# Lag sums copied by two engines and moved in five transfers, a small layer moved from TensorE to VectorE, and zero rows under the spread's matmuls

## What was changed

Three parts change.

1. Lag sums. Before, ScalarE copied all six banks, 0, 2, 4 first and the others between ring pieces; SP then issued eight transfers of parts (`lag_parts`) and the transfer of the coefficients (`lag_coef`) behind them. After, ScalarE copies 0, 2, 4 and VectorE 1, 3, 5. SP issues three transfers, each with the high and the low part, once 0, 1, 2, 3 are there, and then the coefficients. GpSimd issues the other two on its own queue.
2. The gate. Before, the second layer was 18 matmuls against `w_2T` behind unit (5, 1). After, the pooled vector is broadcast over columns, so the first layer's result stands on all 96 partitions; batch norm, the product with `w_2` and its sum are on VectorE, the sigmoid on ScalarE.
3. The spread. `sel` and `taps_t` have 128 partitions instead of 9; GpSimd clears both, and the matmuls take all 128 rows.

```diff
-PARTS = [("H", 1, 0, 3, 0, 1), ("H", 1, 1, 0, 1, 2), ("H", 0, 1, 2, 0, 2), ("H", 0, 5, 3, 2, 1),
-         ("L", 1, 2, 3, 0, 1), ("L", 1, 3, 0, 1, 2), ("L", 0, 3, 2, 0, 2), ("L", 0, 4, 0, 2, 1)]
+PAIRS = [(1, 0, 3, 0, 1), (1, 1, 0, 1, 2), (0, 1, 2, 0, 2)]
+SINGLES = [("H", 0, 5, 3, 2), ("L", 0, 4, 0, 2)]
...
-PE_STATS = {..., (4, 1): "hidden", (5, 1): "dynamic", (6, 1): "turned", (7, 0): "spread"}
+PE_STATS = {..., (4, 1): "hidden", (6, 1): "turned", (7, 0): "spread"}
...
 # SP
-            sp.wait_ge(act_did, at(ACT_STEPS, "acc5"))
-            for kind, dx, load, slot, chunk, n in PARTS:
-                sp.dma_start(parts[kind][chunk * CHUNK:(chunk + n) * CHUNK, dx, :],
-                             acc_sb[slot * CHUNK:(slot + n) * CHUNK, load, :]).then_inc(parts_moved, 16)
+            sp.wait_ge(act_did, at(ACT_STEPS, "acc2"))
+            sp.wait_ge(dve_did, at(DVE_STEPS, "acc3"))
+            for dx, load, slot, chunk, n in PAIRS:
+                sp.dma_start(parts_room[chunk * CHUNK:(chunk + n) * CHUNK, :, dx, :],
+                             acc_sb[slot * CHUNK:(slot + n) * CHUNK, load:load + 3:2, :]).then_inc(parts_moved, 16)
             sp.dma_start(lag_coef[:, :, :], coef_dram).then_inc(coef_loaded, 16)
...
 # GpSimd
+            pool.wait_ge(act_did, at(ACT_STEPS, "acc4"))
+            pool.wait_ge(dve_did, at(DVE_STEPS, "acc5"))
+            for kind, dx, load, slot, chunk in SINGLES:
+                pool.dma_start(parts[kind][chunk * CHUNK:(chunk + 1) * CHUNK, dx, :],
+                               acc_sb[slot * CHUNK:(slot + 1) * CHUNK, load, :]).then_inc(parts_moved_late, 16)
...
+            nc.gpsimd.memset(taps_t[:, :], 0.0).then_inc(spread_zeros, 1)
+            nc.gpsimd.memset(sel[:, :], 0.0).then_inc(spread_zeros, 1)
...
 # TensorE
-                    step(nc.tensor.matmul(bank(6)[0:RED, 0:1], w_1T[:, :], gm1[:, 6:7], start=True, stop=True))
-                elif part == "dynamic":
-                    for t in range(TAPS):
-                        ins = nc.tensor.matmul(bank(4)[0:C, t:t + 1], w_2T[:, t, :], hid[:, :], start=True, stop=True)
+                    step(nc.tensor.matmul(bank(6)[0:C, 0:RED], pooled[:, :], w_1T[:, :], start=True, stop=True))
...
 # VectorE
-            dve.wait_ge(act_did, at(ACT_STEPS, "acc5"))
+            for k in (1, 3, 5):
+                step(nc.vector.tensor_copy(acc_sb[:, k, :], bank(k)[:, 0:LAGN]))
+            act("acc2")
...
+                    step(nc.vector.tensor_tensor(gated[:, :, :], w_2[:, :, :],
+                                                 hid[:, :].unsqueeze(1).to_broadcast([C, TAPS, RED]), ALU.mult))
+                    step(nc.vector.reduce_sum(dyn[:, :], gated[:, :, :], AX))
...
 # ScalarE
             for k in (0, 2, 4):
                 take_sums(k)
-            ring_piece(0)
-            for k in (1, 3):
-                take_sums(k)
-            ring_piece(1)
-            take_sums(5)
-            for j in range(2, RING_FIRST):
-                ring_piece(j)
-            for j in range(RING_FIRST, RING_EARLY):
+            for j in range(RING_EARLY):
                 ring_piece(j)
```

More of the change, by code:

```diff
@@ L65, in held @@
             if name[0] in kinds and int(name.split()[1]) == dx]
-PARTS = [("H", 1, 0, 3, 0, 1), ("H", 1, 1, 0, 1, 2), ("H", 0, 1, 2, 0, 2), ("H", 0, 5, 3, 2, 1),
-         ("L", 1, 2, 3, 0, 1), ("L", 1, 3, 0, 1, 2), ("L", 0, 3, 2, 0, 2), ("L", 0, 4, 0, 2, 1)]
-for _kind, _dx, _load, _slot, _chunk, _n in PARTS:
+PAIRS = [(1, 0, 3, 0, 1), (1, 1, 0, 1, 2), (0, 1, 2, 0, 2)]
+SINGLES = [("H", 0, 5, 3, 2), ("L", 0, 4, 0, 2)]
+for _dx, _load, _slot, _chunk, _n in PAIRS:
     for _i in range(_n):
-        assert LOADS[_load][2][_slot + _i] == f"{_kind}{_chunk + _i} {_dx}"
+        assert LOADS[_load][2][_slot + _i] == f"H{_chunk + _i} {_dx}"
+        assert LOADS[_load + 2][2][_slot + _i] == f"L{_chunk + _i} {_dx}"
+for _kind, _dx, _load, _slot, _chunk in SINGLES:
+    assert LOADS[_load][2][_slot] == f"{_kind}{_chunk} {_dx}"
 MIRROR = [(dx, k) for dx in range(3) for k in range(NLOADS) if held(k, -dx, "L")]
@@ L232, in edge_rows_out @@
     return first, (q + 1) * CU * U - 2 + 2 * (q == CHUNKS - 1)
-PE_STATS = {(0, 1): "v_quad", (1, 1): "x1_squares", (2, 1): "means1", (4, 1): "hidden", (5, 1): "dynamic",
-            (6, 1): "turned", (7, 0): "spread"}
-DVE_STATS = {(0, 1): "v_quad", (1, 1): "x1_squares", (2, 1): "scale", (5, 1): "dynamic", (6, 1): "turned",
+PE_STATS = {(0, 1): "v_quad", (1, 1): "x1_squares", (2, 1): "means1", (4, 1): "hidden", (6, 1): "turned",
+            (7, 0): "spread"}
+DVE_STATS = {(0, 1): "v_quad", (1, 1): "x1_squares", (2, 1): "scale", (4, 1): "hidden", (5, 1): "dynamic", (6, 1): "turned",
              (7, 0): "spread", (7, 1): "bands"}
-ACT_STATS = {2: "std1", 4: "gate"}
+ACT_STATS = {2: "std1", 5: "gate"}
 TAP_LAGS = [(LAGS.index((dx, dy)), (1 - dy) * 3 + 1 - dx) for dx, dy in ((0, 0), (0, 1), (1, -1), (1, 0), (1, 1))]
@@ L314 @@
             + [f"lag_v{k}" for k in range(3)] + ["ring_squares", "dots_t", "lags_turned", "dots_v0", "dots_v1", "logits", "dots_v2", "v_x"]
-            + ["attn_proj", "x1_total", "mean_row", "v_quad", "x1_squares", "means1", "hidden", "dynamic",
+            + ["attn_proj", "x1_total", "mean_row", "v_quad", "x1_squares", "means1", "hidden",
                "taps_turned", "bias_row", "spread"])
@@ L320 @@
               "counts", "rect_rows_turned"]
-             + ["direct2", "direct1", "direct0", "lags0", "lags1", "lags2"] + ["lag_w1", "lag_w3", "lag_w5"]
+             + ["acc1", "acc3", "acc5", "direct2", "direct1", "direct0", "lags0", "lags1", "lags2"] + ["lag_w1", "lag_w3", "lag_w5"]
              + [f"lag_dots{d}" for d in range(NL)]
@@ L326 @@
              + [f"dots_v{k}" for k in range(3)] + ["v_lags_a", "v_lags_b", "v_lags_c", "v_lags_d", "v_lags", "v_dots", "v_quad"]
-             + ["squares1", "mean1", "meansq1", "var1", "vareps1", "rstd1", "channel1", "pooled", "dyn_b2",
+             + ["squares1", "mean1", "meansq1", "var1", "vareps1", "rstd1", "channel1", "pooled", "hidden_scaled", "hidden_shifted",
+                "gated", "dyn", "dyn_b2",
                 "taps1", "taps1_res", "mean1_neg", "bias1", "bias_diag", "taps_turned", "bias_row"]
              + ["spread0", "spread1", "spread2"])
-ACT_STEPS = (["std0", "folded_v", "acc0", "acc2", "acc4", "ring0", "squares0", "acc1", "acc3", "ring1", "squares1",
-              "acc5", "ring2", "squares2", "ring3", "squares3", "ring4", "squares4"]
+ACT_STEPS = (["std0", "folded_v", "acc0", "acc2", "acc4"]
+             + [f"{name}{j}" for j in range(RING_EARLY) for name in ("ring", "squares")]
              + ["lag_w0", "lag_w2", "lag_w4", "lag_w6"]
@@ L338, in at, with build @@
     return steps.index(name) + 1
-def build(nc, x, x_units, x_tiles, x_first, x_blocks, x_bottom, x_edge, x_cols, qkv_wT, dw_t, lag_t, dw_rep, dw_v, proj_wT, w1T, bn, w2T, b2, bias,
+def build(nc, x, x_units, x_tiles, x_first, x_blocks, x_bottom, x_edge, x_cols, qkv_wT, dw_t, lag_t, dw_rep, dw_v, proj_wT, w1T, bn, w2, b2, bias,
           const, select, out, out_edges):
@@ L366, in build @@
         v_dw = sb("v_dw", [C, TAPS])
-        bn_in = sb("bn_in", [RED, 4])
-        bn_sb = sb("bn_scale_shift", [RED, 4])
+        bn_in = sb("bn_in", [C, 4, RED])
+        bn_sb = sb("bn_scale_shift", [C, 4, RED])
         taps = sb("taps", [C + TAPS, 3 * C])[C:C + TAPS, :]
@@ L401, in build @@
         gm1 = sb("gm1", [C, 8])
-        hid = sb("hid", [RED, 1])
+        hid = sb("hid", [C, RED])
         v_stage = ExitStack()
@@ L439, in build @@
         after_stage = ExitStack()
-        w_2T = sb("w_2T", [RED, TAPS, C], stack=after_stage)
+        w_2 = sb("w_2", [C, TAPS, RED], stack=after_stage)
+        gated = sb("gated", [C, TAPS, RED], stack=after_stage)
+        pooled = sb("pooled", [C, C], stack=after_stage)
         spread_stage = ExitStack()
@@ L452, in build @@
         vec1 = sb("vec1", [C, NV], stack=after_stage)
-        taps_t = sb("taps_t", [TAPS, C], stack=after_stage)
+        taps_t = sb("taps_t", [128, C], stack=after_stage)
         bias_diag = sb("bias_diag", [C, C], stack=after_stage)
@@ L461, in build @@
         parts_stage = ExitStack()
-        parts = {name: sb(f"lag_parts_{name}", [C, 2, LAGN], stack=parts_stage) for name in "HL"}
+        parts_room = sb("lag_parts", [C, 2, 2, LAGN], stack=parts_stage)
+        parts = {"H": parts_room[:, 0, :, :], "L": parts_room[:, 1, :, :]}
         direct2 = sb("direct_2", [C, LAGN], stack=parts_stage)
@@ L485, in build @@
         select_stage = ExitStack()
-        sel = sb("select", [TAPS, 12 * 128], stack=select_stage)
+        sel = sb("select", [128, 12 * 128], stack=select_stage)
         select_stage.close()
@@ L515, in build @@
         raw_loaded = [sem(f"raw_loaded_{n}") for n in range(RAW_RING)]
-        selections_loaded, w_2T_loaded = sem("selections_loaded"), sem("w_2T_loaded")
+        selections_loaded, w_2_loaded = sem("selections_loaded"), sem("w_2_loaded")
```

(79 more changed lines are left out.)

## What the kernel has to compute

```python
x = x + L0(_gn(x), qkv_w, qkv_dw_w, proj_w)
x = x + L1(_gn(x), w1, gamma, beta, running_mean, running_var, w2, b2, bias)

# L0: 1x1 conv to q, k, v; 3x3 depthwise conv; attention between channels
q = q / jnp.maximum(jnp.linalg.norm(q, axis=-1, keepdims=True), EPS)   # over the 65536 pixels
k = k / jnp.maximum(jnp.linalg.norm(k, axis=-1, keepdims=True), EPS)
attn = softmax(einsum('bhcn,bhdn->bhcd', q, k) * scale)                # 6 heads of 16 channels
out = conv1x1(einsum('bhcd,bhdn->bhcn', attn, v), proj_w)

# L1: depthwise 3x3 taps that depend on the image (RED hidden values: 96 // 4 = 24)
pooled = jnp.mean(x, axis=(2, 3))
h1 = pooled @ w1.T
h1 = (h1 - running_mean) * jax.lax.rsqrt(running_var + BN_EPS) * gamma + beta
h1 = jax.nn.sigmoid(h1)
wdyn = (h1 @ w2.T + b2).reshape(B, 96, 3, 3)
out = depthwise_conv(x, wdyn) + bias
```

## Where the time went without the edit

| what | before |
|---|---|
| median of 2 runs | 1222.35 us (1188.39 and 1256.30) |
| profiled execution, its own time | 1188.36 us |
| its span, slowest of 8 cores (core 3) | 1186.5 us |
| spans of the cores | 1180.3 to 1186.5 us |
| PE, DVE, ACT, POOL busy | 98%, 81%, 49%, 12% of the span |
| DMA over the span | mean 191 GB/s |
| first three copies of lag sums (ACT) | 820.83 us, for 1.50 us |
| all six copied, first transfer of parts issued | 824.85 us |
| 18 matmuls of the gate's second layer (24 rows) | 218 ns each |
| 24 matmuls of the spread (9 rows) | 270 ns each |

### Profiler output for the unedited kernel

One profiled execution on the slowest core, in us unless ns is written; L12 is line 12 of the kernel. 1 busy time (PEld: TensorE's weight loads), 2 busy tenths in 40 slices (PEclk: granted clock), 3 DMA queues, 4 the chain that ended last, 5 costly groups with the idle time before them and its releaser, 6 DMA issues.

```text
span 1186.5 us, 16085 instructions; the slowest of 8 cores (1180.3 to 1186.5 us)
## 1 busy us (share of the span) xinstructions
PE 1164.2 (98%) x6402; PEld 977.3 (82%) x6402; DVE 955.9 (81%) x1132; ACT 585.8 (49%) x994; POOL 137.9 (12%) x248
## 2 busy tenths in 40 slices
PE   7999999999999999999999999999899999999998
PEld 6888877777777777777777777788799999999998
DVE  2687749899989999988999998994655776777887
ACT  4233355656565566666656656642120443334455
POOL 2011020101010101010101001001210111111100
PEclk9999999999999999999999999999898999999999
DMA  9889744666657576767476757452948888888534
GB/s 273 307 282 334 236 141 126 147 193 142 178 138 202 129 182 153 188 151 192 123 188 156 177 155 162 107 150 58 269 134 247 263 250 251 266 251 245 198 116 163
DMA packets 44806, 226.11 MB, mean 191 GB/s; under 512 B 6956, under 2 KB 8842, under 8 KB 28699
## 3 DMA queue, kind: packets, MB, share of 16 engines
q0 software_dynamic: 20576, 119.95, 37.5%
q1 hardware_dynamic: 23786, 102.07, 28.7%
q10 hardware_dynamic: 370, 3.07, 0.8%
HBM read 146.90 MB, written 77.41 MB: 189 GB/s over the span
## 4 chain that ended last, share of the span: by engine, by line
PE 87%; DVE 5%; ACT 5%; DMA 1%; issue 1%; SPq 0%; ACTq 0%; DVEq 0%
PE banks L827 49%; PE banks L1102 15%; PE banks L1037 10%; PE banks L843 8%; DVE v_sum_b L1161 4%; ACT x_turned L1508 1%; DMA lag_coef<-coef 1%; ACT v_last_tap L1574 1%; PE banks L849 1%; PE banks L812 1%; ACT x_moving L1508 1%; PE banks L950 1%; PE banks L902 1%; ACT v_rows_b L1548 1%; ACT v_sum_b L1570 1%
## 5 line engine op out<-in xcount | busy, mean ns | idle before, releaser
L827 PE MATMUL banks<-x_moving,x_turned 128*128 128x480 f32 x3072 | 746.0, 397 | 0.0
L827 PEld LDWEIGHTS banks<-x_moving,x_turned 128*128 128x128 f32 x3072 | 575.3, 188 | 151.0 <-issue 65.1
L1161 DVE SCALAR_TENSOR_TENSOR v_sum_a<-v_rows_a,v_dw,v_sum_a 96x1024 f32<-96x1024 f32 (+2 forms) x168 | 272.9, 1647 | 18.8 <-ACT v_sum_a L1570 15.9
L1161 DVE SCALAR_TENSOR_TENSOR v_sum_b<-v_rows_b,v_dw,v_sum_b 96x1024 f32<-96x1024 f32 (+1 forms) x161 | 271.5, 1710 | 19.0 <-ACT v_sum_b L1570 16.3
L1700 ACT ACTIVATE y<-banks,bias_all 128x128 f32<-128x128 f32 x384 | 109.4, 368 | 160.2 <-PE banks L1102 159.5
L1438 DVE TENSOR_TENSOR bands<-constants,spread 128x264 f32<-128x264 f32 x384 | 140.6, 424 | 0.8 <-PE banks L1102 0.2
L843 PE MATMUL banks<-v_x,w_fold 96*96 96x512 f32 x256 | 131.7, 595 | 4.5 <-ACT v_rows_b L1548 3.7
L1508 ACT ACTIVATE x_moving<-x_turned_raw 128x768 fp32r<-128x768 f32 x110 | 87.7, 836 | 96.5 <-PE banks L827 75.5
L1037 PE MATMUL banks<-out_w,v_in 97*128 97x128 f32 x1016 | 122.7, 280 | 0.6 <-DVE x_even L1395 0.6
L1147 DVE TENSOR_TENSOR x_turned<-x_turned_raw,x_turned 128x1152 fp32r<-128x1152 f32 x64 | 86.4, 1349 | 42.3 <-ACT x_turned L1508 42.2
L1037 PEld LDWEIGHTS banks<-out_w,v_in 97*128 97x128 f32 x1016 | 119.4, 196 | 0.8 <-issue 0.7
(11 more groups left out here) (242 smaller groups left out, 636.5 us busy)
## 6 DMA issues: line engine op xcount, KB each, us to landing
x_turned_raw<-in_x_tiles SPq DMA_DIRECT2D x64, 576.0 KB, 6.5
v_x<-in_x_units POOLq DMA_DIRECT2D x32, 768.0 KB, 10.8
v_in<-v SPq DMA_DIRECT2D x32, 768.0 KB, 7.4
v<-v_last_tap POOLq DMA_DIRECT2D x31, 768.0 KB, 10.6
x_in<-in_x_blocks SPq DMA_DIRECT2D x24, 768.0 KB, 9.9
out<-y POOLq DMA_DIRECT2D x72, 256.0 KB, 6.6
v_x<-in_x_units POOLq DMA_DIRECT2D x12, 1024.0 KB, 10.2
v<-v_sum_a POOLq DMA_DIRECT2D x16, 768.0 KB, 7.5
```

Of the source, the lines that this page charges most:

```text
L827: ins = nc.tensor.matmul(bank(k)[:, 0:LAGN], xt[:, slot, start:start + 128], xm[:, p, first:first + 5, :].rearrange("p s c -> p (s c)"), s ...
L1161: return nc.vector.scalar_tensor_tensor(made, rows, v_dw[:, t:t + 1], made, ALU.mult, ALU.add)
```

## On the chip

The edit saved 0.98% of the run time.

| | before | after |
|---|---|---|
| median time | 1188.66 us (8 runs, 1187.20 at the lowest) | 1176.71 us (9 runs, 1175.66 at the lowest) |
| span of the slowest core in the profiled execution | 1186.5 us (core 3) | 1174.0 us (core 0) |
| spans of the eight cores | 1180.3 to 1186.5 us | 1173.0 to 1174.0 us |
| granted clock, by core | 0.994 to 0.997 | 1.0, one core 0.999 |

The kernel is faster by 1%: 0.9902 of the time before, 95% interval 0.9890 to 0.9914, which is 11.95 us by the medians. (Some runs of every kernel are disturbed and take up to 13% longer, as one of the two behind the earlier median of 1222.35 us did, so all ratios are of undisturbed runs, and the times of two experiments that were disturbed in every run are not used.)

A forecast was written before the change was run, and what follows sets the result against it. TensorE, busy for 98% of the span, was taken as the bound; 6 + 2 + 1.6 + 1.8 + 0.9 = 12.3 us off 1188.4 gave 1176 us, range 1170 to 1184 us.

The forecast's parts named there:

- the earlier landing: Stage after the lag sums: coefficients and lags both there near 837 us, about 6 us saved.
- What made them earlier: Lag-sum stage: two engines copying, first transfer near 822.4 not 824.85 us, coefficients after three issues of 0.6 us, near 824.4.
- they land near 836.6: Lag-sum stage: coefficients issued near 824.4 us, taking about 12.2 us to land as before.
- The clock behind the wait: After 843.7 us: clock of 0.50 and 0.73 goes, 3 us given back, 2 counted since VectorE may set the pace.
- The reading of which wait ends last: Stage after the lag sums: the last wait to end is for the coefficients, issued at 830.87 us behind eight transfers.
- The gate's matmuls: In the units: 18 matmuls go, 1.61 us, and the clock drop over the 32 matmuls behind, 1.8 us.
- The zero rows under the spread: 48 matmuls behind the spread: 1.8 us lost, regained only if zero rows keep the clock up; half counted, 0.9 us.
- The strongest way to no gain: Coefficients sharing DMA engines land no sooner, clock drops as before; only 1.6 us remain, less GpSimd's delays: 1187 or 1190 us.

## Afterwards

### Why the prediction was right, and which of its terms were off

**The time.** 1176 us were forecast, from 1170 to 1184, and 1176.71 us measured, where the kernel before took 1188.66 us. The mechanisms named (an earlier landing of the coefficients, less work, and a clock that is kept) were the right ones. Three sizes were off: the earlier landing by 1.45 us too much, the clock behind it by 1.16 us and the clock behind the spread by 0.9 us too little. That the sum came within 1 us is partly luck.

**The main cause is the earlier landing of the attention coefficients, and the clock that is kept because TensorE no longer idles for them.** Between the slowest cores of the two traces the coefficients came 4.55 us earlier behind the first copy of lag sums (22.20 us to 17.65 us), and the 36 matmuls behind them took 6.06 us and not 9.22, another 3.16 us: 7.7 of the 12.5 us between the two spans. Shown by undoing it: with the coefficients' transfer held back until 832.54 us, so that they came 22.48 us behind the first copy, and every other part of the change in place, the kernel took 1184.02 us, 7.3 us over the 1176.71 of the change.

**What made them earlier.** The prediction had the first transfer of parts go out sooner because two engines copy, and three transfers ahead of the coefficients where there were eight. The coefficients left 3.41 us behind the first copy, where about 3.6 were forecast and 10.04 stood before. (The forecast's own steps, a first transfer at 822.4 us and three issues of 0.6 us, make 824.2 and not the 824.4 it gives; measured were 822.70 us and 2.11 us for the three.) Most of it is the number of transfers: with eight put back on SyncE's queue, behind the last copy, and the copies still shared, the coefficients left 8.40 us behind the first copy and the kernel took 1182.22 us. Of these 4.99 us more, 0.56 are the later start and the rest the longer row. So 5.5 us of the time hang on the transfers and on when they start; the copies were not run alone, and what is left of the stage's 7.7 us for them is about 2 us, an estimate by subtraction. Most issues held SyncE's queue for about 0.6 us, one of the eight for 1.62. The Trainium skill, "DMA: Bandwidth & Descriptors", section "Issuing engines are not separate DMA queues", says that issuing from several engines saves only the time of initiating, usually small beside the transfer. The traces agree that what is saved is the time of issuing; but here eight initiations took 6.02 us ahead of a transfer of 12.14 us on the path that set the end, which is not small. What the two issues on GpSimd's queue gave by themselves no run here shows.

**The step that was mis-sized: "they land near 836.6".** The prediction took the 12.2 us of before for the coefficients' transfer and saved 6 us. It took 14.21 us and was used at 839.05, so the term was 4.55 us. It is longer on every core: 12.9 to 14.2 us, where it was 11.0 to 12.4 before. Issued at 824.81, it still shares the DMA engines with the parts, which land until about 828; held back until 832.54, when the parts are long there, it took 12.22 us (10.9 to 12.2 on the eight cores). So the early issue costs the time; that it is the sharing with the parts fits this, but was not tested by itself.

**The clock behind the wait.** Of 3 us of slow work the prediction counted 2 back, on the ground that VectorE would then set the pace at 0.5 us per product. All of it came back (3.16 us): VectorE's 13 products ran in 7.35 us without a gap, and TensorE's 36 matmuls needed only 6.06 us beside them. The two errors of this stage, 1.45 us too much and 1.16 too little, nearly cancel: 8 forecast, 7.7 measured.

**The reading of which wait ends last** was made from the slowest core alone, and is not the whole of it. On cores 1 and 4 of the kernel before, TensorE waited for the last parts and not for the coefficients. The clock fell behind this wait too: the 26 matmuls behind it took 7.71 and 7.59 us there, and 6.12 on cores 5 and 6, where cores 0, 2, 3 and 7 needed 4.44. The chain of core 1 (start, us, what), which spans 1183.7 us:

```profile
830.02 2.01 DMA lag_parts_L<-acc_sb
...
833.99 7.71 PE banks L941 x26
841.70 8.45 PE banks L950 x52
```

In the kernel after, these 26 take 4.39 us on all eight cores. With the coefficients' transfer moved ahead of the eight transfers of parts in the kernel before, the last of the parts took 10.23 us to land and the kernel 1194.36 us, slower by 6 us. Two waits lay a few us apart, and the shorter row of transfers moved both. That the lags would come sooner too was in the prediction (the wait of 2.07 us for them did go); this run shows that early coefficients are worth nothing when the parts pay for them. To load the coefficients before this stage, or on a queue of their own, was not tried.

**The gate's matmuls** were forecast to save their 1.61 us and 1.8 us of low clock behind them; the traces of the slowest cores show 1.61 and 1.79. Put back as unread work of 24 rows they took 1.61 us, the 32 matmuls behind them 5.40 us on four of eight cores, and the kernel 1179.66 us. With 96 rows instead, the 32 matmuls took 3.68 us on every core in two traces, and the kernel took 1177.63 us. So the fall goes with the few rows of these matmuls.

**The zero rows under the spread** were counted at half, 0.9 us, since nothing measured told whether rows of zeros keep the clock up. Here they do: with the 9 rows of taps filled up to 128 by zeros, the 48 matmuls behind the spread took 5.39 us and not 7.18, 1.79 us less, on all eight cores. With the 9 rows alone again the clock fell on seven of eight cores and the kernel took 1179.21 us, 2.5 us more. The term was 0.9 us too small by the traces, and 1.6 by that run, in which the fall on the slowest core was longer (8.17 us for the 48).

**The strongest way to no gain** was that the coefficients, sharing the DMA engines, would land no sooner, for 1187 us. The transfer did become 2 us longer (12.14 to 14.21), against 6.6 us gained in the time of issue. This way also left too small a gain: it let what is won behind the gate's and the spread's matmuls go with the coefficients, though it does not hang on them. With the coefficients as late as before, the kernel took 1184.02 us, still 4 us less than the kernel before beside it (1188.11).

The Trainium skill, "TensorE: Matmul & The Clock Gate", Part 1, names two states of this clock, 2.4 GHz when busy and 1.2 GHz when idle or cold. The traces agree on the two levels (1.00 and 0.50; the values between, such as 0.73, stand in windows between stretches of the two) and on the fall behind TensorE's wait for the coefficients. They differ on "busy": behind the matmuls of 9 and 24 rows it was at 0.50 in stretches where TensorE is recorded as busy for all of the time (2.00 of 2.00 us from 899.30 and from 909.60 us in the kernel before), and there the measurement decides.

### What to carry to other kernels

In a short stage where one transfer sets the end, count what is issued ahead of it on its queue: each issue here cost 0.6 us, and one access pattern over two source blocks replaced two transfers. Read every core for what ends last, not the slowest alone (here two of eight waited for another transfer than the slowest did), and before a transfer is moved ahead of another, price what the other will then wait for. Small matmuls of few rows in the middle of dense work can cost more behind them than in them (here 1.79 us and 1.61); look at the same group's time behind each of them, and try rows of zeros, since zeros here kept the clock.

### What was not expected of the hardware

- Rows of zeros kept the clock up: behind matmuls with 9 rows of taps and 119 of zeros it fell on no core of eight, with the 9 rows alone on seven.
- The falls are not certain. Behind 18 matmuls of 24 rows the clock fell on four of eight cores (on five in the kernel before); behind a wait of 2.21 us one core kept the clock and behind one of 2.02 us another lost it (6.06 and 9.42 us for the same 36 matmuls). A kernel timed by the slowest of eight cores pays when any of them falls. With the falls gone, the cores also lie closer together: those of the kernel before spread over 6.2 us (1180.3 to 1186.5) and those of the kernel after over 1.0 us (1173.0 to 1174.0).
- Small transfers of parts (60 to 120 KB) issued behind one of 1872 KB on the same queue took 9.6 to 10.7 us to land on the slowest core, where they took 2.4 to 2.7 us ahead of it.
